# A recommender tower: the sums over the embedding positions made by GpSimd as four additions of halves

## The diff under test

The two reductions of VectorE per chunk are removed. r01 (two slots) and r2 become one tile r with three slots, and GpSimd adds the halves of the 16 positions of both in place, four times, each step waiting for the one before; the last step writes the sums. In a chunk's round the additions stand after the third subtraction of layer 1, ahead of four gathers; those of the last chunk stand at the end.

```diff
-        r01 = sb("r01", [P, 2, N])
-        r2 = sb("r2", [P, N])
-        sum01 = sb("sum01", [P, 2, BATCH_CHUNKS, B])
-        sum2 = sb("sum2", [P, 2, BATCH_CHUNKS, B])
+        r = sb("r", [P, 3, N])
+        sums = sb("sums", [P, 2, 2, BATCH_CHUNKS, B])
...
+            def sum_over_d(c):
+                m, k, slot = c // BATCH_CHUNKS % 2, c % BATCH_CHUNKS, c % 2
+                if c // BATCH_CHUNKS >= 2 and k == 0:
+                    pool.wait_ge(mlp_done, PIECES * (c // BATCH_CHUNKS - 2) + T1)
+                pool.wait_ge(acc_copied, LAYER_NO[2, c] + 1)
+                both = r[:, slot:3:2 - slot, :]
+                for step in range(3):
+                    n = N // 2 >> step
+                    nc.gpsimd.tensor_tensor(both[:, :, 0:n], both[:, :, 0:n], both[:, :, n:2 * n], ALU.add
+                                            ).then_inc(halved, 1)
+                    pool.wait_ge(halved, 3 * c + step + 1)
+                nc.gpsimd.tensor_tensor(sums[:, :, m, k], both[:, :, 0:B], both[:, :, B:2 * B], ALU.add
+                                        ).then_inc(summed, 1)
...
                 low(1, c, P3)
+                if c >= 1:
+                    sum_over_d(c - 1)
                 gather(c + 3, range(2, 6))
...
+            sum_over_d(CHUNKS - 1)
...
-            def sums(c):
-                m, k = c // BATCH_CHUNKS % 2, c % BATCH_CHUNKS
-                dve.wait_ge(acc_copied, LAYER_NO[1, c] + 1)
-                nc.vector.tensor_reduce(sum01[:, m, k], r01[:, c % 2].rearrange("p (d b) -> p b d", b=B), AX.X,
-                                        ALU.add).then_inc(r01_summed, 1)
-                dve.wait_ge(acc_copied, LAYER_NO[2, c] + 1)
-                nc.vector.tensor_reduce(sum2[:, m, k], r2[:].rearrange("p (d b) -> p b d", b=B), AX.X,
-                                        ALU.add).then_inc(r2_summed, 1)
...
                     layer0(c + 1)
-                if c >= 1:
-                    if c // BATCH_CHUNKS >= 2 and c % BATCH_CHUNKS == 1:
-                        dve.wait_ge(mlp_done, PIECES * (c // BATCH_CHUNKS - 2) + T1)
-                    sums(c - 1)
                 layer12(2, c)
-            sums(CHUNKS - 1)
```

More of the change, by code:

```diff
@@ L188, in build @@
         hb_ready = sem("hb_ready")
-        r01_summed = sem("r01_summed")
-        r2_summed = sem("r2_summed")
+        halved = sem("halved")
+        summed = sem("summed")
         mlp_done = sem("mlp_done")
@@ L453, in mlp @@
                     pe.wait_ge(xt_copied, min(BATCH_CHUNKS * (m + 1) + 4, CHUNKS))
-                    pe.wait_ge(r01_summed, BATCH_CHUNKS * (m + 1))
-                    pe.wait_ge(r2_summed, BATCH_CHUNKS * (m + 1))
+                    pe.wait_ge(summed, BATCH_CHUNKS * (m + 1))
                 else:
@@ L460, in mlp @@
                     nc.tensor.matmul(out, wt1d[:, cols], dense[:, m * NB:(m + 1) * NB], start=True, stop=False)
-                    nc.tensor.matmul(out, wt1[:, 0, cols], flat(sum01[:, m % 2]), start=False, stop=False)
-                    last = nc.tensor.matmul(out, wt1[:, 1, cols], flat(sum2[:, m % 2]), start=False, stop=True)
+                    nc.tensor.matmul(out, wt1[:, 0, cols], flat(sums[:, 0, m % 2]), start=False, stop=False)
+                    last = nc.tensor.matmul(out, wt1[:, 1, cols], flat(sums[:, 1, m % 2]), start=False, stop=True)
                 elif piece < T1 + T2:
@@ L575, in direct0 @@
                 if c >= 2:
-                    act.wait_ge(r01_summed, c - 1)
-                return relu(r01[high_rows, c % 2, :], acc_of(0, c), high_rows, 0)
+                    act.wait_ge(summed, c - 1)
+                return relu(r[high_rows, c % 2, :], acc_of(0, c), high_rows, 0)
             def acc_of(layer, c):
@@ L584, in out2 @@
                 if c >= 1:
-                    act.wait_ge(r2_summed, c)
-                relu(r2[:], src, slice(0, S), 2).then_inc(acc_copied, 1)
+                    act.wait_ge(summed, c)
+                relu(r[:, 2, :], src, slice(0, S), 2).then_inc(acc_copied, 1)
             def mlp(m, piece):
@@ L638, in _ @@
                 high(2, c, P1)
-                relu(r01[low_rows, c % 2, :], src, low_rows, 1).then_inc(acc_copied, 1)
+                relu(r[low_rows, c % 2, :], src, low_rows, 1).then_inc(acc_copied, 1)
                 if m is not None:
```

## What the kernel has to compute

```python
for i, S in enumerate([128, 128, 128]):
    out = relu(einsum('bfd,bgd,fgs->bsd', x, h, Wr) + bs[i][None, :, None])
    if i != 2:
        h, direct = (out[:, :S // 2], out[:, S // 2:])
    else:
        direct = out
    outs.append(direct)
z = sum(concatenate(outs, axis=1), axis=-1)          # the sum over the 16 positions
h = maximum(concatenate([z, dense_ctx], axis=1) @ W_top1 + b_top1, 0.0)
h = maximum(h @ W_top2 + b_top2, 0.0)
y = h @ W_top3
```

## The kernel as it stood

| | before |
|---|---|
| median of 3 runs | 1408.32 us (1405.28 to 1408.42) |
| the profiled execution: its own time | 1408.09 us |
| its span | 1406.3 us |
| mean granted TensorE clock | 0.96 of full speed |
| TensorE matmul (PE) busy | 1240.1 us, 88% |
| VectorE (DVE) busy | 1205.3 us, 86% |
| GpSimd (POOL) busy | 1032.5 us, 73% |
| ScalarE (ACT) busy | 835.0 us, 59% |
| chain that ended last, by engine | PE 70%, ACT 11%, POOL 7%, issue 5%, DMA 3%, DVE 2% |

### One profiled run, no edit

One profiled execution on the slowest core, in us unless ns is written; L12 is line 12 of the kernel. 1 busy time (PEld: TensorE's weight loads), 2 busy tenths in 40 slices (PEclk: granted clock), 3 DMA queues, 4 the chain that ended last, 5 costly groups with the idle time before them and its releaser, 6 DMA issues.

```text
span 1406.3 us, 13036 instructions
## 1 busy us (share of the span) xinstructions
PE 1240.1 (88%) x4272; PEld 819.7 (58%) x4272; DVE 1205.3 (86%) x933; ACT 835.0 (59%) x960; POOL 1032.5 (73%) x519
## 2 busy tenths in 40 slices
PE   0488999898999989999999989999899998999977
PEld 0245656665566656566566656666565665665654
DVE  1579999989996999999997799999999699999971
ACT  1356565666664666666656665656666556666651
POOL 7567778877785877787787687788777588774541
PEclk9899999999999999999999999999999999999988
DMA  6864554454445454445544345545554344544100
GB/s 153 169 148 95 114 122 98 107 123 110 95 95 109 85 123 109 95 95 114 122 97 108 79 89 123 122 97 107 123 115 95 80 96 108 123 109 99 32 1 1
DMA packets 78939, 143.64 MB, mean 102 GB/s; under 512 B 45326, under 2 KB 50694, under 8 KB 74775
## 3 DMA queue, kind: packets, MB, share of 16 engines
q1 hardware_dynamic: 68487, 140.16, 44.4%
q0 software_dynamic: 10240, 2.64, 2.9%
q10 hardware_dynamic: 144, 0.01, 0.0%
HBM read 138.50 MB, written 4.26 MB: 102 GB/s over the span
## 4 chain that ended last, share of the span: by engine, by line
PE 70%; ACT 11%; POOL 7%; issue 5%; DMA 3%; DVE 2%; SPq 0%; ACTq 0%; DVEq 0%; POOLq 0%
PE acc L432 18%; PE acc L443 17%; PE acc L444 16%; PE acc L445 16%; ACT hb L537 6%; POOL zl L291 4%; ACT zh L534 3%; POOL xg L283 3%; DVE zl L363 2%; DMA ly<-x_rows 1%; PE misc L466 1%; ACT r L537 1%; DMA xg<-in_table,index 1%; PE misc L461 1%; PE misc L460 1%
## 5 line engine op out<-in xcount | busy, mean ns | idle before, releaser
L291 POOL TENSOR_TENSOR zl<-zs,zh 128x1536 fp32r<-128x1536 f32 x192 | 671.0, 3496 | 264.4 <-ACT zh L534 261.3
L443 PE MATMUL acc<-zh,ws 128*128 128x512 f32 (+1 forms) x1024 | 479.8, 469 | 110.4 <-DVE zl L363 101.6
L432 PE MATMUL acc<-zp,wp 128*128 128x512 f32 (+1 forms) x960 | 441.8, 596 | 4.1 <-DVE zp L348 4.1
L444 PE MATMUL acc<-zl,ws 128*128 128x512 f32 (+1 forms) x1024 | 419.0, 409 | 0.0
L445 PE MATMUL acc<-zh,ws 128*128 128x512 f32 (+1 forms) x1024 | 417.6, 408 | 0.0
L283 POOL DMA_INDIRECT xg<-in_table,index x320 | 359.9, 1125 | 75.5 <-issue 67.9
L534 ACT CAST zh<-zs 128x1536 fp32r<-128x1536 f32 x192 | 283.4, 1476 | 173.4 <-PE acc L445 133.0
L353 DVE TENSOR_TENSOR zs<-xa,hb 128x1536 f32<-128x1536 f32 x192 | 335.1, 1745 | 23.3 <-issue 12.7
L363 DVE TENSOR_TENSOR zl<-zd,zh 128x1024 fp32r<-128x1024 f32 (+1 forms) x224 | 273.2, 1219 | 91.0 <-ACT zh L534 90.2
L534 ACT CAST zh<-zd 128x1024 fp32r<-128x1024 f32 (+1 forms) x224 | 226.4, 1011 | 170.0 <-DVE zd L358 168.4
L443 PEld LDWEIGHTS acc<-zh,ws 128*128 128x128 f32 (+1 forms) x1024 | 201.2, 197 | 216.1 <-issue 139.3
(11 more groups left out here) (32 smaller groups left out, 166.4 us busy)
## 6 DMA issues: line engine op xcount, KB each, us to landing
xa<-x_rows SPq DMA_DIRECT2D x128, 640.0 KB, 9.7
ly<-x_rows SPq DMA_DIRECT2D x96, 320.0 KB
lx<-x_rows SPq DMA_DIRECT2D x96, 160.0 KB
xg<-in_table,index POOLq DMA_INDIRECT x320, 3.4
x_rows<-xt SPq DMA_DIRECT2D x64, 40.0 KB, 4.1
wt<-in_wt SPq DMA_DIRECT2D x2, 512.0 KB, 15.6
zp<-in_w SPq DMA_DIRECT2D x1, 960.0 KB, 7.5
wt<-in_w SPq DMA_DIRECT2D x1, 960.0 KB, 9.9
```

The lines of the kernel that those rows point to most:

```text
L291: nc.gpsimd.tensor_tensor(zl[:, slot, 0:op.tiles], zs[:, n % POOL_RING, 0:op.tiles], zh[:, slot, 0:op.tiles].bitcast(F32), ALU.subtract).t ...
L432: last = nc.tensor.matmul(out, wp[layer][:, at + j, :], zp[0:rows, n % PLAIN_RING, j, :], start=(first and j == 0), stop=(final and j == o ...
L443: nc.tensor.matmul(out, low, zhj, start=(first and j == 0), stop=False)
L444: nc.tensor.matmul(out, high, zlj, start=False, stop=False)
```

## Measured

Run time stayed within half a per cent, up by 0.27%.

The changed kernel takes 1411.4 us (median of 9 runs, 1410.51 to 1414.42) against 1408.32 us (9 runs, 1405.28 to 1411.13): a ratio of 1.0027, 95% interval 1.0018 to 1.0036. The ratio makes it about 3.8 us slower (0.0027 times 1408.3; the interval goes from 2.5 to 5.1 us), while the two medians differ by 3.1 us; the whole interval lies above 1. The profiled execution took 1410.69 us with a span of 1408.9 us.

The account below looks back on a forecast made before the run. The prediction took TensorE to bound the kernel, its stop per chunk unchanged. Only the unhidden last sum added time: 1408.3 + 1.9 = 1410.2 us, range 1405.0 to 1421.0.

Parts of the forecast that it names:

- its stop in each chunk hangs on ScalarE: Start of layer 2: TensorE's 2.83 us stop per chunk waits through zl for ScalarE's ReLUs and cast, so it stays.
- The 2 us per chunk: VectorE, each chunk: two removed reductions of about 1.02 us each were to leave only idle time.
- The strongest way to a slower kernel: Layer 0 products: additions stop VectorE for 2.9 us, zs starts 1.0 us later, 0.4 us per chunk, about 1422 us.
- the main line: Layer 2 in each chunk: zs can start about 0.3 us earlier, but ScalarE takes it up no sooner.
- Four additions take about 2.9 us: GpSimd, each chunk: 960 columns are 2.2 us, with three waits on its own results an estimated 2.9 us.
- The end grows by 1.9 us: Between last ReLU and top layers: additions of about 2.9 us replace a 1.01 us reduction with nothing hiding them, +1.9 us.

## Looking back

### Why the prediction was right, and where a term was missing

The main cause of the measured 3.8 us (ratio 1.0027; the medians are 1411.4 and 1408.32 us) is the last chunk's sum, which nothing hides. With this one sum put back on VectorE and the other 31 chunks on GpSimd, the kernel took 1409.4 us, the time of before within its interval (0.9993 to 1.0013). With this one sum moved to GpSimd and the other 31 on VectorE as before, it took 1412.7 us, a ratio of 1.0032 (1.0021 to 1.0044).

- *TensorE bounds the kernel, and its stop in each chunk hangs on ScalarE, so taking work from VectorE gains nothing.* Right. The stop, at the start of layer 2, was 2.83 us before and after, and TensorE's idle time ended by VectorE's last subtraction was 101.6 and 101.5 us over the whole kernel. With GpSimd's additions moved behind the four gathers VectorE was busy 54 us less (1150.9 against 1204.9 us), and the kernel was no faster, 1413.3 us.
- *The 2 us per chunk become idle time of VectorE.* Wrong, though it did not matter for the time. VectorE stayed 1204.9 us busy. The additions came to lie beside its layer 0 products (zd and three products zp), whose two inputs are in SBUF. Those products were busy 216.5 us instead of 156.0 (the page's 94.1 + 122.4 against 61.6 + 94.4): 60.5 us came back of the 65.6 us that 64 reductions of 1.025 us had taken. Where the additions were moved behind the gathers, zd fell from 3.31 to 2.15 us in the median.
- The Trainium skill, page "SBUF — State Buffer", section "Who interferes with whom", says that a VectorE instruction with two SBUF inputs contends with a GpSimd instruction that reads SBUF, and that one with at most one SBUF input, outside certain modes, does not. The traces agree: zd, 1.23 us at the least, took 3.37 us beside a subtraction and an addition, and in the kernel with the additions behind the gathers the product zs, with one input in PSUM, took its usual 1.75 us while an addition that began within 0.01 us of it ran.
- *The strongest way to a slower kernel: the additions stop VectorE's products and delay zs beyond its slack, 0.4 us per chunk, about 1422 us.* The blocking came, the price did not. After the change zs, the first product of layer 2, began 1.90 us behind the first of ScalarE's six ReLUs instead of 1.63 us; it was neither 0.3 us earlier, as the main line had it, nor 1.0 us later. It ended at 736.85 us and ScalarE took it at 737.20: 0.35 us of slack were left of the 0.6 us of before.
- *Four additions take about 2.9 us.* Right where they are alone: from 1378.86 to 1381.85 us is 2.99 us at the end of the kernel. In a chunk they took 5.6 us (727.88 to 733.50), stopped in turn by VectorE's products. They still fitted: the low part of layer 2, for which GpSimd sat idle 4.16 us before, now came right behind the gathers, and in both kernels it began 0.08 us after ScalarE's cast had ended (740.63 and 738.76 us).
- *The end grows by 1.9 us.* The term was right (TensorE's pause grew by 2.03 us), but it was the only one, and the step fails there: the sum took it that the top layers behind the pause would be as long as before. In the trace they were not: 25.3 us instead of 21.3, at a granted clock of 0.53 instead of 0.68 of full speed, after a pause of 3.94 us instead of 1.91. With 14 matmuls that nothing uses put into that pause the same additions were followed by top layers of 18.7 us at a clock of 0.82, and the kernel took 1406.7 us. So the clock is the second half of the cost. In the timed runs it is an estimated 1.1 to 2.5 us, what is left of the measured 3.1 to 4.5 us without the 2.0 us of the pause; that is less than the 4.0 us of the two traces. How the clock falls differs between executions: in the trace of the kernel with the additions behind the gathers, after the same pause of 3.94 us, the top layers took 22.7 us at a clock of 0.62.
- The Trainium skill, page "TensorE: Matmul & The Clock Gate", section "Part 1: The HAM clock gate", has it that "the default state is throttled, and activity releases the throttle". The kernel with the added matmuls agrees in that activity kept the full clock for longer (0.82 against 0.53).

The total, 1410.2 us, was near 1411.4 us because the missing term is small beside the whole. The change itself was forecast at 1.9 us and came to 3.1 us by the medians and 3.8 us by the ratio, so the place of the loss and its first half were foreseen, and that the total came so near owes something to the size of the kernel.

The part ahead of the last ReLU, which ended 3.3 us earlier in the changed kernel's trace, hides no loss. From the first chunk's direct output of layer 2 (a ReLU of ScalarE into r) to the last chunk's the traces show 1272.4 us before the change and 1270.7 after; 1271.6 with the last sum on VectorE, 1271.5 with only the last sum on GpSimd, 1271.2 with the 14 added matmuls and 1271.2 with the additions behind the gathers. Of the 3.3 us, 1.8 lie in this stretch and the rest ahead of it, before any addition has run. Whether the 1.8 us between the longest and the shortest of these stretches are more than what executions of one kernel differ by stays open, and so does what decides in one execution how long the clock stays down in the top layers.

### What to carry to other kernels

An operation that is hidden in every round of a loop but the last is priced by the last: compare its latency there, and look at what TensorE's clock does behind a longer pause, because the matmuls that follow may cost more than the pause. An engine that is relieved of work gains nothing if its consumer is late anyway; before moving elementwise work from VectorE to GpSimd, look at which VectorE instructions with two SBUF inputs run beside it, since they may take back the time that was freed.

### What the runs showed of the hardware that was not expected

VectorE's products and GpSimd's additions, both with two SBUF inputs, stopped each other in turn instead of one engine giving way throughout: in the chunk shown, four additions that take 2.99 us alone took 5.6 us, while the four layer 0 products took 7.2 us (726.87 to 734.05), and 5.0 us (726.39 to 731.41) with the additions out of their way. The first addition took 1.26 us, no longer than alone, while the product zd beside it took 3.37 us; the second took 1.62 us instead of 0.72.

After the longer pause (3.94 us) TensorE stayed at 1.2 GHz for most of the 25.3 us of the top layers (mean 0.53 of full speed). Fourteen matmuls ahead of them were worth 6.6 us of their time (25.3 to 18.7 us).
